# Smaller expert places, two halves of h in one stationary operand, and a reordered last pair

### Which function is being tuned?

```python
x = x + xattn(layernorm(x), ctx, ctx, wq, wk, wv, wo)      # softmax over 375 + 112 keys, output projection
h = layernorm(x)                                           # 896 tokens x 512
top_v, top_i = top_k(softmax(h @ gate.T), 2); top_v /= top_v.sum()
for e in range(8):                                         # I = 1024
    hidden = silu(h @ gate_w[e].T) * (h @ up_w[e].T)
    x += w[:, e] * (hidden @ down[e].T)
```

### What was edited?

The last three places shrink from 224, 224, 192 to 208, 208, 176 rows. In units 0 to 5 of the last expert, hh and hl of the rows from 128 on stand side by side as one stationary operand of 128 columns, so that two of the three products with the second tile become one; ScalarE copies the lower half of that result out, and VectorE adds both halves in two operations of its own before the last two. Units 6 and 7 accumulate in other banks. In the last pair the difference dl and the sums of the masks move behind the second maximum, and two conversions of units move to later places on ScalarE. SyncE issues one more load of a unit ahead of its wait for the scatters.

```diff
-CAPS = [256, 256, 256, 256, 224, 224, 224, 192]
+CAPS = [256, 256, 256, 256, 224, 208, 208, 176]
+TAIL = 64
...
-        hh = [at(f"hh{n}", [128, CAP], F32R, o_e + 4096 + n * 1024) for n in range(2)]
-        hl = [at(f"hl{n}", [128, CAP], F32R, o_e + 6144 + n * 1024) for n in range(2)]
+        hb = [at(f"hb{n}", [128, 2 * CAP], F32R, o_e + 4096 + n * 2048) for n in range(2)]
+        hh, hl = [b[:, 0:CAP] for b in hb], [b[:, CAP:2 * CAP] for b in hb]
...
+        def last_two(it, u):
+            return isinstance(it, int) and it == NE // 2 - 1 and u >= UB - 2
+        def packed(it, u):
+            return isinstance(it, int) and it == NE // 2 - 1 and IT <= u < UB - 2
...
+        LAST = [YB[1][0], GB[0][0]]
+        def pe_down_both(i, b, wh, wl):
+            o = YB[1][1]
+            def both():
+                return nc.tensor.matmul(o[:, :], hb[b][:, 128:128 + 2 * TAIL], wh, start=i == 0, stop=i == IT - 3)
+            if i == 0:
+                both()
+            nc.tensor.matmul(o[0:TAIL, :], hh[b][:, 128:128 + TAIL], wl, start=False, stop=False)
+            if i:
+                last = both()
+            if i == IT - 3:
+                last.then_inc(y_low, 1)
...
-            for t in range(2):
+            if packed(it, u):
+                pe_down_both(i, b, wh, wl)
+            for t in range(1 if packed(it, u) else 2):
                 n = rows_of(cap(it, u // IT), t)
-                o = YB[u // IT][t][0:n, :]
+                o, first = YB[u // IT][t][0:n, :], i == 0
+                if t and last_two(it, u):
+                    o, first = LAST[1][0:n, :], i == IT - 2
...
# ScalarE, the last pair
-                if not more:
-                    gap(p - 1)
                 do_exp(B, 1)
...
-                    hi_u(0, 0)
+                    gap(p - 1)
                     hi_vn(B, 1, PJ[1])
                 hi_a(B, 1, T[0])
...
                 if not more:
-                    hi_u(0, 1)
+                    hi_u(0, 0)
                 do_o(A, 0, PJ[0])
...
                     hi_o(A, 0, T[1])
+                    hi_u(0, 1)
...
# ScalarE, the end
+            act.wait_ge(y_free, NE)
+            act.wait_ge(y_low, 1)
+            copy(ys[0:TAIL, 1, :], YB[1][1][TAIL:2 * TAIL, :], low_ok)
...
# VectorE: topk is cut in two; gaps holds dl and the sums
+            def gaps(p):
                 v.tensor_tensor(dl[:, :], mx8[:, :, 1], mx8[:, :, 0], ALU.subtract).then_inc(gap_in, 1)
                 dve.wait_ge(masked, p + 1)
...
                 do_max(B, 1)
+                if not more:
+                    gaps(p - 1)
...
-                    v.tensor_tensor(hl[b][:, 0:n], hf[b][:, 0:n], hh[b][:, 0:n].bitcast(F32), ALU.subtract)\
-                        .then_inc(h_ok, 1)
+                    if packed(it, u):
+                        v.tensor_tensor(hl[b][:, 0:128], hf[b][:, 0:128], hh[b][:, 0:128].bitcast(F32), ALU.subtract)
+                        v.tensor_tensor(hh[b][:, 128 + TAIL:TAIL + n], hf[b][:, 128:n], hh[b][:, 128:n].bitcast(F32),
+                                        ALU.subtract).then_inc(h_ok, 1)
...
                 dve.wait_ge(far_in, 32)
+                dve.wait_ge(low_ok, 1)
+                n = rows_of(CAPS[NE - 1], 1)
+                for part in (YB[1][1], ys[:, 1, :]):
+                    link(v.scalar_tensor_tensor(so_far[0:n, 1, :], part[0:n, :], xe[1][0:n, 1, D:D + 1],
+                                                so_far[0:n, 1, :], ALU.mult, ALU.add))
...
# SyncE
-            load_ahead(0, range(LG))
+            load_ahead(0, range(LG + 1))
             sp.wait_ge(x2_out, 16 * (NB - 1) + 16 * 2)
             for a in range(2):
                 sp.wait_ge(scattered[a], sent(a, PAIRS))
...
-                for u in range(UB):
+                for u in range(1, UB + 1):
```

More of the change, by code:

```diff
@@ L483, in build_kernel @@
         y_added, y_free = sem("y_added"), sem("y_free")
+        y_low, low_ok = sem("y_low"), sem("low_ok")
         far_in = sem("far_in")
@@ L615, in pe_down @@
             wh, wl = uh[u % GU][:, 2 * D:UW], ul[u % GU][:, 2 * D:UW]
-            for t in range(2):
+            if packed(it, u):
+                pe_down_both(i, b, wh, wl)
+            for t in range(1 if packed(it, u) else 2):
                 n = rows_of(cap(it, u // IT), t)
-                o = YB[u // IT][t][0:n, :]
+                o, first = YB[u // IT][t][0:n, :], i == 0
+                if t and last_two(it, u):
+                    o, first = LAST[1][0:n, :], i == IT - 2
                 s = slice(128 * t, 128 * t + n)
-                nc.tensor.matmul(o, hh[b][:, s], wh, start=i == 0, stop=False)
+                nc.tensor.matmul(o, hh[b][:, s], wh, start=first, stop=False)
                 nc.tensor.matmul(o, hh[b][:, s], wl, start=False, stop=False)
@@ L1355, in _ @@
             topk(PAIRS - 1)
+            gaps(PAIRS - 1)
             picks()
@@ L1391, in experts @@
                     link(v.tensor_copy(hh[b][:, 0:n], hf[b][:, 0:n]))
-                    v.tensor_tensor(hl[b][:, 0:n], hf[b][:, 0:n], hh[b][:, 0:n].bitcast(F32), ALU.subtract)\
-                        .then_inc(h_ok, 1)
+                    if packed(it, u):
+                        v.tensor_tensor(hl[b][:, 0:128], hf[b][:, 0:128], hh[b][:, 0:128].bitcast(F32), ALU.subtract)
+                        v.tensor_tensor(hh[b][:, 128 + TAIL:TAIL + n], hf[b][:, 128:n], hh[b][:, 128:n].bitcast(F32),
+                                        ALU.subtract).then_inc(h_ok, 1)
+                    else:
+                        v.tensor_tensor(hl[b][:, 0:n], hf[b][:, 0:n], hh[b][:, 0:n].bitcast(F32), ALU.subtract)\
+                            .then_inc(h_ok, 1)
                     if more or u + LG < UB:
@@ L1446, in finish @@
                     dve.wait_ge(y_mm, 2 * NE - 1 + t)
-                    v.scalar_tensor_tensor(ys[0:n, t, :], YB[1][t][0:n, :], xe[1][0:n, t, D:D + 1], so_far[0:n, t, :],
+                    v.scalar_tensor_tensor(ys[0:n, t, :], LAST[t][0:n, :], xe[1][0:n, t, D:D + 1], so_far[0:n, t, :],
                                            ALU.mult, ALU.add).then_inc(y_ok, 1)
@@ L1847, in _ @@
                 load_xe(row(1, 1), 1)
+                load_ahead(NE // 2, range(LG, LG + 1))
                 def first_bodies(r):
```

### What does the profiler show before the change?

One profiled execution on the slowest core, in us unless ns is written; L12 is line 12 of the kernel. 1 busy time (PEld: TensorE's weight loads), 2 busy tenths in 40 slices (PEclk: granted clock), 3 DMA queues, 4 the chain that ended last, 5 costly groups with the idle time before them and its releaser, 6 DMA issues.

```text
span 433.8 us, 6773 instructions
## 1 busy us (share of the span) xinstructions
PE 424.5 (98%) x2456; PEld 363.5 (84%) x2456; DVE 341.7 (79%) x664; ACT 251.9 (58%) x428; POOL 106.6 (25%) x148
## 2 busy tenths in 40 slices
PE   8999999999999999999999999999999999999994
PEld 6978988888887788887888888888888888888883
DVE  5875655766667679889898889898999999998872
ACT  4667535534643656567566656666666666656640
POOL 7062071252328438102000200300300300300331
PEclk9999999999999999999999999999999999999999
DMA  8998994414676285685955966874885884975611
GB/s 262 337 334 254 298 221 156 169 38 141 230 140 250 99 287 175 216 317 177 287 185 181 243 218 183 237 253 153 207 301 176 245 277 158 263 253 172 165 37 42
DMA packets 27624, 90.41 MB, mean 208 GB/s; under 512 B 2656, under 2 KB 8800, under 8 KB 27584
## 3 DMA queue, kind: packets, MB, share of 16 engines
q1 hardware_dynamic: 24288, 81.96, 58.8%
q0 software_dynamic: 3296, 7.95, 8.5%
HBM read 75.78 MB, written 14.12 MB: 207 GB/s over the span
## 4 chain that ended last, share of the span: by engine, by line
PE 86%; DVE 5%; DMA 3%; POOL 1%; ACT 1%; issue 1%; SPq 1%; POOLq 0%; DVEq 0%
PE PJ L511 11%; PE T L511 11%; PE PJ L513 6%; PE T L513 5%; PE T L308 3%; PE PJ L295 3%; PE PJ L297 3%; PE PJ L296 3%; PE SC L620 3%; PE SC L622 3%; PE SC L621 3%; PE SC L341 2%; PE SC L325 2%; PE SC L329 2%; PE SC L327 2%; PE R L620 2%
## 5 line engine op out<-in xcount | busy, mean ns | idle before, releaser
L1066 DVE TENSOR_TENSOR ul<-ng,uh 128x1536 fp32r<-128x1536 f32 (+1 forms) x64 | 111.4, 1741 | 6.4 <-ACT uh L788 3.5
L788 ACT ACTIVATE uh<-ng 128x1536 fp32r<-128x1536 f32 x64 | 94.6, 1478 | 1.5 <-DMA ng<-in_units 1.5
L511 PE MATMUL PJ<-eb,uh 128*128 128x512 f32 (+2 forms) x248 | 83.1, 383 | 0.6 <-DVE eb L1066 0.6
L511 PE MATMUL T<-eb,uh 128*128 128x512 f32 (+2 forms) x248 | 83.6, 384 | 0.0
L513 PE MATMUL T<-eb,ul 128*128 128x256 f32 (+2 forms) x248 | 67.3, 271 | 0.0
L513 PE MATMUL PJ<-eb,ul 128*128 128x256 f32 (+2 forms) x248 | 67.1, 270 | 0.0
L1649 POOL DMA_INDIRECT out<-ys,yidx x14 | 24.5, 1750 | 160.3 <-ACT ys L988 158.1
L511 PEld LDWEIGHTS PJ<-eb,uh 128*128 128x128 f32 x248 | 46.6, 188 | 8.8 <-issue 1.0
L511 PEld LDWEIGHTS T<-eb,uh 128*128 128x128 f32 x248 | 46.6, 188 | 8.2
L513 PEld LDWEIGHTS T<-eb,ul 128*128 128x128 f32 x248 | 47.0, 190 | 1.3
L513 PEld LDWEIGHTS PJ<-eb,ul 128*128 128x128 f32 x248 | 47.0, 190 | 1.3
(11 more groups left out here) (271 smaller groups left out, 928.3 us busy)
## 6 DMA issues: line engine op xcount, KB each, us to landing
ng<-in_units SPq DMA_DIRECT2D x64, 768.0 KB, 4.8
vs<-in_ctxn SPq DMA_DIRECT2D x8, 768.0 KB, 4.9
kTs<-in_ctxT SPq DMA_DIRECT2D x8, 750.0 KB, 7.9
slots<-zero SPq DMA_DIRECT2D x8, 514.0 KB, 11.9
xe<-slots SPq DMA_DIRECT2D x8, 514.0 KB, 4.2
wTs<-in_weights SPq DMA_DIRECT2D x8, 512.0 KB, 8.2
xt<-in_x SPq DMA_DIRECT2D x7, 256.0 KB, 14.4
out<-xt SPq DMA_DIRECT2D x7, 256.0 KB, 4.4
```

The costliest lines, as they stand in the source:

```text
L511: nc.tensor.matmul(o[:, 0:2 * c].rearrange("p (h s) -> p h s", h=2), wh, both[:, k, :, 0:c], start=k == 0, stop=False)
L788: nc.scalar.activation(o, i, ACT.Copy).then_inc(s, 1)
L1066: v.tensor_tensor(o, whole, hi.bitcast(F32), ALU.subtract).then_inc(s, 1)
```

### How long did it take before?

| what | value |
|---|---|
| time, median of 3 runs | 437.0 us (435.64 to 437.03) |
| the profiled execution | 435.63 us, its span 433.8 us |
| granted TensorE clock | 0.999 of full speed |
| busy: TensorE, VectorE, ScalarE, GpSimd | 98%, 79%, 58%, 25% |
| waits of TensorE, 126 to 215 us | 0.6 us for VectorE's eb, 0.5 us for ScalarE's ex |
| VectorE per unit of the last expert | ul 1.76, us 0.35, hf 0.36, hh 0.27, hl 0.36, gs 0.35 us |
| a unit's conversion on ScalarE (uh) | 1.48 us |
| one unit on TensorE, last expert | 3.65 us |

### What was expected?

The prediction took TensorE, busy 98% of the span, to bound the kernel almost everywhere. Its terms, -3.1 - 1.4 + 0.6 - 1.1 - 0.6 + 0.5 = -5.1 us, led from 437.0 to about 432.0 us, range 430.0 to 434.4.

### What happened to the run time?

Faster: a run takes 0.78% less time than it did.

The changed kernel took 432.64 us (median of 4 runs, 431.88 to 432.93) beside 436.64 us before (4 runs, 435.64 to 437.03): ratio 0.9922, 95% interval 0.9904 to 0.994. That is 3.4 us less by the ratio (2.6 to 4.2 us by its interval); the two medians lie 4.0 us apart.

The account below looks back on a forecast made before the run.

Parts of the forecast that it names:

- Fewer columns count: Gate and up products of the last three experts: about 0.016 us less a step per 16 rows, 3.1 us less in all.
- Packing: Last expert: six units lose one TensorE product of 0.23 us each, 1.4 us less.
- The give-back: Last expert: VectorE needs about 3.7 us a unit, TensorE about 3.3; partly absorbed by one unit's slack, 0.6 us more.
- The last pair: Last pair of the attention: dl and two short sums moved behind the second maximum release about 1.4 us, net 1.1 less.
- The feared cost of the later conversions: ScalarE, last pair: two conversions of units, now later, may cost 0.3 us.
- Unit 7's load: Load issued ahead of the scatters: removes TensorE's one wait for eb, 0.6 us less.
- The end: Tail: two more additions of about 0.75 us before the last two, VectorE idle 1.1 us there; about 0.5 us more.
- The overflow branch: If an expert has more rows than its smaller place: three more passes of some 240 us, about 1150 us; slower 0.03.

### Why was the prediction right, and where it was not?

**The outcome.** Faster was forecast, at 432.0 us with a range of 430.0 to 434.4; the kernel took 432.64 us. The sum behind it, 5.1 us less, was too large: the measured ratio of 0.9922 is 3.4 us, at most 4.2. Its five terms came out at about 2.3, 0.5, 0.7 and 0.1 us less and 1.2 us more, not at 3.1, 0.8, 1.1 and 0.6 less and 0.5 more. That the time still came within 0.64 us of the forecast is in part luck. The main cause is the three smaller places: put into the kernel before alone they gave 2.3 us (433.54 us, ratio 0.9947, interval 0.9928 to 0.9966), and the trace finds 0.93, 0.86 and 0.49 us in the three experts that they touch.

**Fewer columns count, because TensorE, busy 98% of the span, sets the pace: 3.1 us less.** The mechanism was right, the size too large. The forecast took 0.016 us a step for 16 rows from steps of 0.35 us at 256 and 0.29 us at 192 rows, which give 0.015. That price held: by the mean distance of their starts, steps fell from 0.314 to 0.298 us between 224 and 208 rows, and from 0.281 to 0.268 us between 192 and 176. Two neighbouring steps of TensorE's timeline, before at 224 rows and after at 208 (start, duration, operation):

```profile
344.95 0.38 PE L511 MATMUL T<-eb,uh 128*128 128x448 f32 x1
...
345.26 0.37 PE L511 MATMUL T<-eb,uh 128*128 128x448 f32 x1
```

```profile
343.24 0.36 PE L521 MATMUL T<-eb,uh 128*128 128x416 f32 x1
...
343.54 0.37 PE L521 MATMUL T<-eb,uh 128*128 128x416 f32 x1
```

Experts 5 and 6, with 64 steps each, gave 0.92 and 0.86 us. The term that was too large is the last expert's: the smaller place alone gave only 0.49 us there, where its first seven units, 56 steps at 0.014, would give 0.8. One of the seven intervals was no shorter (3.77 us, 3.73 before); why is not shown. In its last unit nothing was gained at all: its gate and up products are single ones without a long one beside them, 24 products in 2.65 us at 192 and at 176 columns. TensorE's timelines, start, duration, operation, of before and of after:

```profile
424.11 0.27 PE L297 MATMUL T<-eb,ul 128*128 128x192 f32 x1
424.22 0.28 PE L295 MATMUL T<-eb,uh 128*128 128x192 f32 x1
```

```profile
418.83 0.28 PE L297 MATMUL T<-eb,uh 128*128 128x176 f32 x1
418.95 0.27 PE L298 MATMUL T<-eb,ul 128*128 128x176 f32 x1
```

They start 0.11 us apart at 192 and at 176 columns alike. The Trainium skill, in "TensorE: Matmul & The Clock Gate", section "LDWEIGHTS (loading the stationary operand)", gives the nanoseconds of a load of the stationary operand as its columns over 1.2, whatever the contraction dimension; an estimate from that page is 107 ns for 128 columns. The two traces agree with it in the distance: their loads of 128 columns start 0.11 us apart too, though each is recorded with 0.19 us. That the loads set the distance is argued from this and not shown by a run.

**Packing: 1.4 us less for six products fewer, 0.6 us given back because VectorE would need 3.7 us a unit.** The give-back was foreseen, its cause was not: the step that failed is that VectorE's durations were added up and taken for its pace, and that the waits across engines were left out. With its sum of the next gate products put ahead of the low part of a later unit's weights, VectorE did a whole unit in 3.28 us and TensorE's waits went (ratio 0.9905, last expert 24.01 us instead of 24.64 from its first to its last unit). The durations of its seven operations in that unit add to 3.51 us, as some start before the one ahead has ended. In the changed kernel ScalarE's silu waits for VectorE's sum, which stands behind VectorE's low part (1.76 us), which waits for ScalarE's conversion (1.39 us), which stands behind the silu before: a loop of 3.80 us a unit against TensorE's 3.30. The slack hides it for four units; the next two take 3.88 and 3.72 us. Removing the packing made the last expert only 0.54 us longer (25.18 us), where 0.8 was forecast, and the whole kernel no different (ratio 0.9932). That the packing is worth anything in the end is not shown.

**The last pair: 1.4 us freed by moving dl and two short sums out of the chain ahead of the low part of A's weights, 0.3 us lost to later conversions.** Here the step that failed is that the durations in VectorE's chain were counted, when TensorE had waited only 0.5 us for what comes after them. What an operation takes in a chain comes back only about as far as the engine at the end of the chain had waited; behind it TensorE's own queue sets the time. In five profiles with the new order the way from VectorE's maximum for sequence A to the first expert is 29.02 to 29.05 us; with the old order it is 29.24, 29.74 and 30.84 us, and TensorE's wait there none, 0.5 and 1.6 us. So the gain is 0.2 to 1.8 us and was 0.72 between the profiles of before and after. It depends on how many of VectorE's short operations meet GpSimd's subtractions for vl, the low part of the context values: in the three profiles of the old order these began 2.41, 1.86 and 0.63 us ahead of A's maximum. The new order makes the stretch insensitive to that: where they began only 0.86 us ahead, it was 29.04 us all the same. The whole time does not show the gain: with the old order alone put back the ratio was 0.99 (0.9862 to 0.9939), not to be told from 0.9922. The feared cost of the later conversions did not appear.

**Unit 7's load, issued ahead of the wait for the scatters: TensorE's wait for eb goes, 0.6 us less.** The mechanism was right and incomplete. The wait for eb, the two parts of expert 1's rows, went in every kernel with the earlier load. The step that was missed is what the load does to the transfers beside it: the scatters took 8.6 us instead of 7.3 to land in the changed kernel's profile, and the rows of expert 1 came too late there, so that TensorE waited 0.4 us for them. Expert 0 was shorter by about 0.6 us in three of five such profiles and hardly in two; in the changed kernel's it was 0.10 us.

**The end: 0.5 us more for two additions ahead of the last two.** The additions cost 0.28 us: from the last unit's product with the silu (hf) to the first of the last two sums (ys) it is 2.47 us instead of 2.19. Not foreseen was that the stretch from the end of the last scatter's issue to the end of the span grew from 3.54 to 4.48 us. In five profiles with packing it is 4.48 to 4.83 us, in three without 3.26 to 4.18. The smaller number of rows is excluded, since with 64 instead of 48 rows in that scatter it was 4.54. Whether packing causes it, or chance of single profiles has a part in it, stays open.

**The overflow branch**, further rounds for an expert with more rows than its smaller place, was named as the way to a slower end. It was not entered: the traces have no further rounds.

### What carries over to other kernels?

Before a removed operation is counted, ask how long the engine that sets the end had waited for it: TensorE had waited 0.5 us, and the gain was 0.72 us, where 1.4 us of operations were moved. Where the main engine's work per unit is cut, add up the loop that other engines form by the order of their instructions, waits across engines included: in the last expert not each engine's busy time, but the loop's 3.80 us was the next limit, and a swap of two operations opened it. A load moved ahead of a wait also moves into the transfers that were waited for, so read what then comes late.

### What did the runs show of the hardware?

Short operations of VectorE can take eight times as long beside GpSimd's: dl, on 128 x 2 elements, took 1.30 us while GpSimd worked on vl and 0.15 us after that. The low part of a sequence's own values (vnl, for A and then for B), which reads one operand from PSUM, took 0.69 us in both cases. In the changed kernel GpSimd worked on vl from 129.89 to 137.40 us; VectorE's timeline, start, duration, operation:

```profile
130.18 0.69 DVE L1099 TENSOR_TENSOR vnl<-PJ,vnh 112x512 fp32r<-112x512 f32 x1 [0.37 <-ACT vnh L819]
...
141.07 0.69 DVE L1099 TENSOR_TENSOR vnl<-PJ,vnh 112x512 fp32r<-112x512 f32 x1 [1.07 <-ACT vnh L819]
```

The Trainium skill, in "SBUF — State Buffer", section "Who interferes with whom", says that a VectorE instruction with two inputs in SBUF contends with a GpSimd instruction that reads SBUF, and that one with at most one such input, outside the 2-port modes, does not. The traces agree: dl and mnew read SBUF twice and were stretched to 1.30 and 1.33 us, vnl kept its time.
